# Layer 0 of a four-layer attention kernel: weights normalised while they are turned, another order and form of its loads, and doubled products for the first maxima

**Profiler page.** How to read it: one execution, slowest core, us unless ns; L and a number is a source line. 1 busy time by engine, 2 the same in 40 slices (tenths; PEclk the granted TensorE clock), 3 DMA queues, 4 the chain that set the end, 5 groups by cost and what they waited for, 6 DMA issues and landing times.

```text
span 995.8 us, 22621 instructions
## 1 busy us (share of the span) xinstructions
PE 842.1 (85%) x9699; PEld 517.0 (52%) x9699; DVE 579.9 (58%) x1081; ACT 455.9 (46%) x630; POOL 474.5 (48%) x337
## 2 busy tenths in 40 slices
PE   4665379797799999998898999999879689999996
PEld 1343254453266666664542666666545246666663
DVE  1532257656777777641657776665354666676642
ACT  1221123260255555564542666666455246666662
POOL 3313250565647777730335365662524337788500
PEclk9775679899699999999996999999999979999997
DMA  5443730100202222260202034226320113342300
GB/s 166 112 135 122 225 132 0 27 22 12 66 2 79 80 79 49 51 200 32 48 1 77 22 96 119 50 48 237 126 47 1 47 63 110 110 118 64 72 2 10
DMA packets 33276, 76.18 MB, mean 76 GB/s; under 512 B 5688, under 2 KB 18072, under 8 KB 32536
## 3 DMA queue, kind: packets, MB, share of 16 engines
q1 hardware_dynamic: 33176, 74.73, 26.1%
HBM read 46.78 MB, written 0.28 MB: 47 GB/s over the span
## 4 chain that ended last, share of the span: by engine, by line
PE 58%; DVE 27%; DMA 5%; ACT 3%; SPq 3%; issue 2%; POOL 2%; DVEq 0%; POOLq 0%
DVE partmax L1346 17%; PE ps L760 10%; PE ps L432 6%; PE ps L749 6%; DMA ctx<-in_ctxT 5%; PE ps L434 4%; PE ps L433 4%; PE ps L717 4%; PE ps L764 3%; PE ps L777 2%; PE ps L542 2%; PE ps L868 1%; PE ps L724 1%; PE ps L468 1%; PE ps L594 1%
## 5 line engine op out<-in xcount | busy, mean ns | idle before, releaser
L1346 DVE TENSOR_REDUCE partmax<-ps 128x1 f32<-128x500 f32 x504 | 305.8, 672 | 92.5 <-PE ps L717 92.4
L1048 ACT ACTIVATE probT<-ps 125x896 f32<-125x896 f32 x288 | 249.1, 915 | 171.5 <-PE ps L749 171.3
L717 PE MATMUL ps<-kh,qsh 64*128 64x500 f16 (+1 forms) x504 | 152.0, 408 | 13.1 <-DVE partmax L1346 12.4
L749 PE MATMUL ps<-qdst,kst 97*125 97x224 f16 x1152 | 138.9, 264 | 3.8 <-issue 3.5
L749 PEld LDWEIGHTS ps<-qdst,kst 97*125 97x125 f16 x1152 | 122.3, 139 | 24.4 <-issue 9.6
L760 PE MATMUL ps<-probT,val 125*32 125x168 f32 x2304 | 128.8, 312 | 0.3
L717 PEld LDWEIGHTS ps<-kh,qsh 64*128 64x128 f16 (+1 forms) x504 | 38.1, 94 | 94.4 <-DVE partmax L1346 55.8
L764 PE MATMUL ps<-probT,val 125*32 125x56 f32 x2304 | 85.4, 213 | 0.0
L764 PEld LDWEIGHTS ps<-probT,val 125*32 125x32 f32 x2304 | 78.1, 110 | 6.8
L1574 POOL TENSOR_TENSOR qsl<-mask,ql 128x896 f16<-128x896 f16 x24 | 45.8, 1908 | 65.8 <-ACT probT L987 65.8
L1521 POOL TENSOR_TENSOR kh<-krot 128x500 f16<-128x500 f32 x24 | 29.9, 1245 | 96.0 <-DVE krot L1340 96.0
(11 more groups left out here) (274 smaller groups left out, 1438.7 us busy)
## 6 DMA issues: line engine op xcount, KB each, us to landing
ctx<-in_ctxT SPq DMA_DIRECT2D x32, 750.0 KB, 5.5
kst<-kh SPq DMA_DIRECT2D x192, 93.8 KB, 2.2
kst<-kl SPq DMA_DIRECT2D x96, 93.8 KB, 2.2
val<-in_ctxN SPq DMA_DIRECT2D x8, 750.0 KB
ropek<-context_rstd SPq DMA_DIRECT2D x8, 750.0 KB, 6.6
wb<-in_w SPq DMA_DIRECT2D x1, 2053.5 KB, 16.0
wa<-in_w SPq DMA_DIRECT2D x1, 1932.0 KB, 15.8
wb<-in_w SPq DMA_DIRECT2D x1, 1611.5 KB, 7.0
```

Of the source, the lines that this page charges most:

```text
L717: mm(ps[:, ring(r), 0:NC], rows, kh[n.parity][dims, chunk * NC:(chunk + 1) * NC], start=True, stop=True).then_inc(m_sum, 1)
L749: last = mm(ps[0:KP, 2 * (kt % 2) + j // 2, (j % 2) * GQ:(j % 2 + 1) * GQ], kst[e][:, j, kt * KP:(kt + 1) * KP], qdst[e][:, j, :, :].rearr ...
L1048: A(probT[:, kt % PTS, :].rearrange("p (s c) -> p s c", s=2), ps[0:KP, 2 * (kt % 2):2 * (kt % 2) + 2, 0:2 * GQ], ACT.Exp, scale=SCALE).the ...
L1346: nc.vector.tensor_reduce(partmax[:, u * CH + chunk:u * CH + chunk + 1], ps[:, 8 - RING + r % RING, 0:NC], AX.X, ALU.max).then_inc(m_read, 1)
```

**Starting point.**

| what | value |
|---|---|
| median of three runs | 996.75 us |
| profiled execution, its own time | 997.6 us |
| its span | 995.8 us |
| TensorE busy, share of the span | 842.1 us, 85% |
| VectorE / ScalarE / GpSimd busy | 579.9 / 455.9 / 474.5 us |
| granted TensorE clock, mean | 0.921 |
| granted clock, 71 to 86 us / 86 to 101 us | 0.57 / 0.63 |
| granted clock, 250 to 255 us / 260 to 265 us | 1.00 / 0.50 |
| loads, 71 to 86 us: share of the DMA engines, rate | 0.67, 223 GB/s |
| loads, 86 to 101 us: share, rate | 0.24, 67 GB/s |
| DMA packets under 2 KB, of 33276 | 18072 |

**Reference program.**

```python
# layer 0 (B=8, T=56, H=128, context 8 x 1500 x 128)
nx = _layer_norm(x, ln_gamma, ln_beta)
q, k, v = nx @ Wq, prototype_bank @ Wk, prototype_bank @ Wv
scores = einsum('bth,bph->btp', q, k) * H ** (-0.5)
weights = softmax(scores, axis=-1)
evidence = einsum('btp,bph->bth', weights, v)
combined = concatenate([nx, evidence, anchor], axis=-1)
router_probs = softmax(combined @ router_W + router_b)
# experts and gate on combined, out projection, residual
# layers 1, 2, 3: self attention, cross attention to the same context
# (16 heads of 8), feed forward
```

**Modification.** Three things change. In layer 0 ScalarE's exponential also gives the row sums; VectorE inverts them and scales an identity matrix with them, and the weights are turned by a product with that diagonal instead of by a transpose. The column of ones, VectorE's division and one of two products that add up fall away. The rows then lie contiguous in their buffer and one plain load fills it. The statistics of a batch are taken one batch later. In the queue the columns of the next batch are issued ahead of the rows of this one; layer 0's weights come in three parts after the rows of batches 3, 4 and 5, and layer 1's weights come after the loop. In the layers behind, the product of each first maximum is issued twice into the same bank.

```diff
-        ctxn = [... [:, 0:KT * (P + 1)].rearrange("p (t c) -> p t c", c=P + 1) for v in val]
+        ctxn = [... [:, 0:KT * P].rearrange("p (t c) -> p t c", c=P) for v in val]
...
-                sp.dma_start(ctxn[n.parity][:, :, 0:P], rows).then_inc(ctxn_loaded[n.parity], 16)
-            for i in range(2):
-                load0_context(Batch(i))
-                load0_rows(Batch(i))
-            for i in range(2, NB):
-                load0_context(Batch(i))
+                flat = ctxn[n.parity].rearrange("p t c -> p (t c)")
+                sp.dma_start(flat, ctxN[:, batch_columns(n, KT * P)]).then_inc(ctxn_loaded[n.parity], 16)
+            load0_context(Batch(0))
+            for i in range(NB):
+                if i < NB - 1:
+                    load0_context(Batch(i + 1))
                 load0_rows(Batch(i))
-                if i == 4:
-                    sp.dma_start(wa[:, SCORE0:W0[1]], w0[:, SCORE0:]).then_inc(weights_loaded[0], 16)
-                elif i == 6:
-                    sp.dma_start(wb[:, 0:W1[1]], w1).then_inc(weights_loaded[1], 16)
+                if i in THIRDS0:
+                    part = THIRDS0[i]
+                    sp.dma_start(wa[:, part], w0[:, part]).then_inc(weights_loaded[0], 16)
+            sp.dma_start(wb[:, 0:W1[1]], w1).then_inc(weights_loaded[1], 16)
             sp.dma_start(ropek[:], rope).then_inc(small_loaded, 16)
...
 # TensorE: weigh, add_up, turn_weights
-  last = mm(ps[at:at + 32, 7, 360:360 + P + 1], pT0[e][:, t, ...], ctxn[e][:, t, :], ...)
+  last = mm(ps[at:at + 32, 7, 360:360 + P], pT0[e][:, t, ...], ctxn[e][:, t, :], ...)
-  mm(ps[:, 6, 360:360 + NQ], zs[e][:, 0:P], c("row0"), start=True, stop=True)
-  mm(ps[:, 6, 424:424 + NQ], zs[e][:, P:2 * P], c("row0"), start=True, stop=True).then_inc(nd0_ready, 1)
+  mm(ps[:, 6, 360:360 + NQ], zs[e], c("row0"), start=True, stop=True).then_inc(o0_sum, 1)
-  pe.wait_ge(exp0_done, n.count(1, 1))
+  pe.wait_ge(diag0_ready, n.count(1, 1))
-  last = nc.tensor.transpose(ps[0:KP, 6 + t // 6, ...], prob0[n.parity][:, t * KP:(t + 1) * KP], c("ident")[0:NQ, 0:NQ])
+  last = mm(ps[0:KP, 6 + t // 6, ...], prob0[n.parity][:, t * KP:(t + 1) * KP], diag0[n.parity], start=True, stop=True)
...
 # TensorE: max_scores (whole=True for the first maxima of a layer)
-  mm(ps[:, ring(r), 0:NC], rows, kh[...], start=True, stop=True).then_inc(m_sum, 1)
+  for _ in range(2 if whole else 1):
+      last = mm(ps[:, ring(r), 0:NC], rows, kh[...], start=True, stop=True)
+  last.then_inc(m_sum, 1)
...
 # ScalarE
-  A(nd[e], ps[:, 6, 360:360 + 2 * 64]..., ACT.Copy).then_inc(nd_copied, 1)
+  A(obias[:, n.tokens()], ps[:, 6, 360:360 + NQ], ACT.Copy).then_inc(out0_ready, 1)
-  A(prob0[e]..., ACT.Exp, bias=nmax0[:, e:e + 1]).then_inc(exp0_done, 1)
+  A(prob0[e]..., ACT.Exp, bias=nmax0[:, e:e + 1], accum_out=sums0[:, e:e + 1]).then_inc(exp0_done, 1)
...
 # VectorE
+  def inverse_sums(n):
+      e = n.parity
+      dve.wait_ge(exp0_done, n.count(1, 1))
+      step(nc.vector.reciprocal(rinv0[:, e:e + 1], sums0[:, e:e + 1]))
+      ts(diag0[e], c("ident")[0:NQ, 0:NQ], rinv0[:, e:e + 1], None, ALU.mult).then_inc(diag0_ready, 1)
...
+  for i in range(NB):
+      n = Batch(i)
+      largest(n)
+      if i:
+          statistics(n.plus(-1))
+      inverse_sums(n)
+      if i:
+          aggregate(n.plus(-1))
+  statistics(Batch(NB - 1))
+  aggregate(Batch(NB - 1))
```

More of the change, by code:

```diff
@@ L76 @@
 SCORE0 = W0[0]["v"][0]
+THIRDS0 = {3 + i: slice(SCORE0 + i * (W0[1] - SCORE0) // 3, SCORE0 + (i + 1) * (W0[1] - SCORE0) // 3) for i in range(3)}
 MAXIMA = [(0, 0), (0, 4), (0, 1), (0, 5), (0, 3), (0, 2), (0, 6), (1, 0), (1, 4), (1, 3), (1, 1), (1, 5), (1, 2), (1, 6), (2, 3),
@@ L203, in pixart_kernel @@
         osums = sb("osums", [P, NBLK, NT])
-        ctxn = [v[:, :, :].rearrange("p t c -> p (t c)")[:, 0:KT * (P + 1)].rearrange("p (t c) -> p t c", c=P + 1) for v in val]
+        ctxn = [v[:, :, :].rearrange("p t c -> p (t c)")[:, 0:KT * P].rearrange("p (t c) -> p t c", c=P) for v in val]
         flatp = probT[:, :, :].rearrange("p t c -> p (t c)")
@@ L216, in pixart_kernel @@
         flato = osums[:, :, :].rearrange("p i t -> p (i t)")
-        zs = [flato[:, e * 2 * P:(e + 1) * 2 * P] for e in range(2)]
-        rinv0 = flato[:, 4 * P:4 * P + NQ]
-        nd = [flato[:, 5 * P + e * 2 * NQ:5 * P + (e + 1) * 2 * NQ].rearrange("p (i q) -> p i q", q=NQ) for e in range(2)]
+        zs = [flato[:, e * P:(e + 1) * P] for e in range(2)]
+        diag0 = [flato[0:NQ, 2 * P + e * NQ:2 * P + (e + 1) * NQ] for e in range(2)]
+        sums0 = flato[0:NQ, 2 * P + 2 * NQ:2 * P + 2 * NQ + 2]
+        rinv0 = flato[0:NQ, 2 * P + 2 * NQ + 2:2 * P + 2 * NQ + 4]
         logits = osums[:, 0:NE, :]
@@ L268, in pixart_kernel @@
         rstd_loaded = [sem(f"rstd_loaded{e}") for e in range(2)]
[L269 to L272, removed]
+        split0, s0_ready, max0_ready, exp0_done, t0_done, pT0_ready, z0_ready, zs_ready, o0_sum, out0_ready = map(sem, (
+            "split0", "s0_ready", "max0_ready", "exp0_done", "t0_done", "pT0_ready", "z0_ready", "zs_ready", "o0_sum", "out0_ready"))
+        stats0_done, aggr0_done, rstd_ready, rstd_turned, rstd_copied, rstd_stored, diag0_ready = map(sem, (
+            "stats0_done", "aggr0_done", "rstd_ready", "rstd_turned", "rstd_copied", "rstd_stored", "diag0_ready"))
         wc_sum, wc_ready = sem("wc_sum"), sem("wc_ready")
@@ L340, in load0_rows @@
                     sp.wait_ge(stats0_done, n.count(1, -1))
-                rows = ctxN[:, batch_columns(n, KT * P)].rearrange("p (t c) -> p t c", c=P)
-                sp.dma_start(ctxn[n.parity][:, :, 0:P], rows).then_inc(ctxn_loaded[n.parity], 16)
-            for i in range(2):
-                load0_context(Batch(i))
-                load0_rows(Batch(i))
-            for i in range(2, NB):
-                load0_context(Batch(i))
-                load0_rows(Batch(i))
-                if i == 4:
-                    sp.dma_start(wa[:, SCORE0:W0[1]], w0[:, SCORE0:]).then_inc(weights_loaded[0], 16)
-                elif i == 6:
-                    sp.dma_start(wb[:, 0:W1[1]], w1).then_inc(weights_loaded[1], 16)
+                flat = ctxn[n.parity].rearrange("p t c -> p (t c)")
[4 more added lines that the diff above has]
+                    load0_context(Batch(i + 1))
+                load0_rows(Batch(i))
+                if i in THIRDS0:
+                    part = THIRDS0[i]
+                    sp.dma_start(wa[:, part], w0[:, part]).then_inc(weights_loaded[0], 16)
+            sp.dma_start(wb[:, 0:W1[1]], w1).then_inc(weights_loaded[1], 16)
             sp.dma_start(ropek[:], rope).then_inc(small_loaded, 16)
@@ L467, in weigh @@
                             at = 32 * (2 * (t % 2) + half)
-                            last = mm(ps[at:at + 32, 7, 360:360 + P + 1], pT0[e][:, t, 24 * half:24 * half + 32], ctxn[e][:, t, :], start=t < 2, stop=t >= KT - 2)
+                            last = mm(ps[at:at + 32, 7, 360:360 + P], pT0[e][:, t, 24 * half:24 * half + 32], ctxn[e][:, t, :], start=t < 2, stop=t >= KT - 2)
                     last.then_inc(z0_ready, 1)
@@ L474, in add_up @@
                     pe.wait_ge(zs_ready, n.count(1, 1))
-                    mm(ps[:, 6, 360:360 + NQ], zs[e][:, 0:P], c("row0"), start=True, stop=True)
-                    mm(ps[:, 6, 424:424 + NQ], zs[e][:, P:2 * P], c("row0"), start=True, stop=True).then_inc(nd0_ready, 1)
+                    mm(ps[:, 6, 360:360 + NQ], zs[e], c("row0"), start=True, stop=True).then_inc(o0_sum, 1)
                 def turn_weights(n):
-                    pe.wait_ge(exp0_done, n.count(1, 1))
+                    pe.wait_ge(diag0_ready, n.count(1, 1))
                     if n.base:
-                        pe.wait_ge(nd_copied, n.count(1))
+                        pe.wait_ge(out0_ready, n.count(1))
                     mm(ps[0:1, 6, 500:501], ident16[:, 0:1], ident16[:, 0:1], start=True, stop=True)
                     for t in range(KT):
-                        last = nc.tensor.transpose(ps[0:KP, 6 + t // 6, (t % 6) * NQ:(t % 6 + 1) * NQ], prob0[n.parity][:, t * KP:(t + 1) * KP], c("ident")[0:NQ, 0:NQ])
+                        last = mm(ps[0:KP, 6 + t // 6, (t % 6) * NQ:(t % 6 + 1) * NQ], prob0[n.parity][:, t * KP:(t + 1) * KP], diag0[n.parity], start=True, stop=True)
                     last.then_inc(t0_done, 1)
@@ L501, in layer0 @@
                 pe.wait_ge(out0_ready, NB)
-                pe.wait_ge(weights_loaded[0], 16)
+                pe.wait_ge(weights_loaded[0], 16 * len(THIRDS0))
                 mm(bank(2), w(0, "v"), obias[:], start=True, stop=True).then_inc(ev_sum, 1)
@@ L716, in max_scores @@
                 rows = qsh[n.parity][:, :, :].rearrange("p h q -> p (h q)")[dims, u * P:(u + 1) * P]
-                mm(ps[:, ring(r), 0:NC], rows, kh[n.parity][dims, chunk * NC:(chunk + 1) * NC], start=True, stop=True).then_inc(m_sum, 1)
+                for _ in range(2 if whole else 1):
```

(32 more changed lines are left out.)

**Effect.** Run time went down by 3.4%.

The changed kernel takes 963.81 us (median of four runs, 960.29 to 966.03), against 998.78 us of before beside it: ratio 0.9655, interval 0.9620 to 0.9691, or 34.5 us less. Ratios compare fast runs alone and the gains in us are worked out from them, so a gain can differ by about 1 us from the difference of two medians. The profiled spans went from 995.8 to 964.2 us, 31.6 us less.

A forecast was written before the change was run, and what follows sets the result against it. Loads bound layer 0 before, TensorE's own round after; 996.75 less 47 (earlier evidence), 3.5 (VectorE's fills) and 6.5 us (doubled first maxima) gave about 940 us, between 925 and 958 with 8 chances in 10.

The forecast's parts named there:

- Loads bind layer 0 before: Layer 0 before: loads set its end, evidence at 140.31 us, with waits of 11.33 and 11.84 us behind whole weight loads.
- Loads no longer bind after: Layer 0 after: TensorE's own round binds instead; evidence at about 89 us, or 93 with some delay behind the weight thirds.
- TensorE's round of 7.7 us: Layer 0's loop, each batch at full clock: weighing 1.53, turning 3.0, score products about 2, adding up and copy wait 1.2 us.
- half clock only as an extreme: Strongest way to slower: 13.5 us a layer 0 batch, evidence no earlier than about 130 us, about 1001 us; slower by over 1%: 0.02.
- Turning as an ordinary product: Layer 0: turning as a float32 product needs two records per tile instead of one, 3.0 us a batch against 1.51.
- The fills of VectorE: End of layer 0: evidence no longer needs VectorE, so its two fills start earlier and end about 3.5 us sooner against it.
- The stages behind layer 0, put at no change: Layers behind layer 0: the forecast's sum has no term for them except 6.5 us for the doubled first maxima.
- The doubled first maxima: First maxima of three layers: two products keep the clock up, about 2.2 us a layer, 6.5 us in all.

**Why the direction was right and the size was not.**

The forecast was 940 us, and the kernel took 963.81 us, a gain of 34.5 us where 57 were expected. The main cause of the gain is that in layer 0 the columns of the next batch are issued ahead of the rows of this one. TensorE's waits for columns in the loop fell from 39.1 to 2.0 us, and the product that takes the evidence starts at 107.7 us instead of 140.4. With only that order put back the changed kernel took 995.04 us, ratio 0.9967 to the kernel before (0.9930 to 1.0004); the waits came to 23.2 us and the evidence product started at 137.4 us. With the new order and place of the loads alone in the kernel before, it started at 107.5 us, and 975.50 us were taken, 24.3 us less than before.

The step that failed is the length of TensorE's round in layer 0, which the forecast took at full clock: 7.7 us a batch. From one turning to the next it took 9.7 us on the mean, at a granted clock of 0.75. In the profiled spans 31.6 us were gained, 25 fewer than forecast, and 14 of these 25 lie before the evidence.

- **Loads bind layer 0 before: right, with the wrong part in front.** The forecast gave the two waits behind whole weight loads first place. The queue issues in order, and its wait for a free rows buffer also held the columns behind it. Putting the weights back in their old places made the evidence 10.2 us later in the one trace, of the slowest of four runs; the time was 968.00 us, not clearly apart from the changed kernel.
- **Loads no longer bind after: nearly right.** The forecast had TensorE's own round bind, and allowed some 4 us of delay behind the weights; TensorE waited 2.0 us for columns in all. Loads of columns of 13.35 and 14.32 us remain on the chain, beside rounds of TensorE that were nearly as long. With the rows cut into 112 and 13 partitions no load was on the chain from 30 to 105 us, yet the fourth to sixth round, which had ended with a wait for columns, took 29.7 us against 29.8. The evidence product started 6.2 us earlier there, by other rounds at a higher clock, and no gain in time is shown (968.55 us). The loads themselves did differ: the rows fill 125 partitions, and where they load, the share of the DMA engines is 0.32 to 0.33 at 125 to 138 GB/s, against 0.97 at 350 GB/s beside it. Five of 16 engines are 0.31. Cut into 112 and 13 partitions the share was 1.00 in such stretches. The Trainium skill, in "DMA: Bandwidth & Descriptors", section "Why a DMA increments its semaphore by 16 and not by 1", says that a DMA uses the largest number of engines up to 16 that divides the slowest dimension of both sides; for 125 that is five, and the trace agrees with its share of 0.32 to 0.33.
- **TensorE's round of 7.7 us: this step failed.** The one round that ran undisturbed at full clock took 7.9 us, so the sum of products is right; the clock was not full. The first two rounds took 12.3 and 10.7 us, 7.2 us over. The fourth to sixth took 10.2, 9.9 and 9.7 us, 6.1 us over, of which 2.0 are waits for columns and 4.1 slower products. The last turning took 5.28 us in place of 2.82 and the last weighing 2.79 in place of 1.52. Slower products make about 15 us by these rows, and the evidence came at 107.62 us where 93 was forecast. In the page before, the clock in this loop is 0.57 and 0.63 in two stretches, TensorE being idle for part of them; the forecast took it that the clock is full once the loads are out of the way, and priced half clock only as an extreme, 13.5 us in every batch. Why the clock fell stays open. Waits for columns were not needed for it, as it also fell with the rows cut in two, where there were none.
- **Turning as an ordinary product: right.** 2.82 us a batch was measured for the 3.0 us estimated, against 1.51 us as a transpose. It buys the division's absence, but with the new order of loads alone, and the old turning, the evidence was as early. No gain in time is shown for it either: the new order alone took 975.50 us, and with the new turning, whole rows and later statistics added, but each first maximum issued once, it was 979.99 us.
- **The fills of VectorE: mis-sized.** As the evidence no longer needs VectorE, its two buffer fills were to end 3.5 us sooner against it. From the evidence to the end of layer 0 it took 36.3 us before and 34.6 after, 1.7 us less, as TensorE's own products then filled the stretch without a break.
- **The stages behind layer 0, put at no change: missed.** The self attention of layer 1 took 64.03 us against 57.95, at a granted clock of 0.56 and 0.59 in stretches where it had been 0.82 and 1.00. So 6.1 of the 34.3 us that layer 0 gained in the profiled spans were given back: 4.1 by slower products and 1.8 by a longer wait, as one VectorE operation on the chain took 2.92 us in place of 0.64. Why that operation was slower stays open. That earlier evidence sets this off is not shown: with the rows cut in two, and evidence earlier still, this stage took 57.29 us, and with the old order of loads, and evidence at 137.4 us, it took 60.93.
- **The doubled first maxima: right in mechanism, wrong in place.** Alone in the kernel before they gave 4.2 us (1.0 to 7.5), where 6.5 were forecast. During the maxima the clock then stayed at 1.00 where it had fallen to 0.50. The forecast had 2.2 us in each of three layers. In the changed kernel layer 1 gained nothing, as its maxima began at half clock and took 13.1 us in place of 12.4; the stretch behind them fell by 1.0 us in layer 2 and 2.0 us in layer 3. Another 3.7 us were gained at the end of layer 3, far behind the maxima, where the forecast had nothing. That end took 16.4 to 16.5 us in all five profiled kernels with doubled products and 19.6 to 20.1 us in the three without. So in the profiled pair the sum of 6.6 us meets the forecast by luck. With each of these products issued once in the changed kernel the loss was larger: 979.99 us, ratio 0.9813 to before against 0.9655. Why the clock differs so far behind the maxima stays open.

**What to carry to other kernels.**

In a queue that issues in order, look for a wait that stands in front of a load which doesn't need it; moving that load ahead of the wait was worth more here than all other parts of the change. When a wait goes away, price the round that takes its place at the clock that the trace shows in that loop, and not at full clock: here that was 9.7 us a batch in place of 7.7. Beside the length of a load on the chain of waits, read how long the engine behind it stood idle for it: here 0.26 us for a load of 14.32 us. A share of the DMA engines that stays at a simple fraction can mean that a load doesn't spread over all engines, and the number of its partitions is the first thing to look at. Compare stages of unchanged code too before a gain or a loss is put down to the change.

**What the runs showed of the hardware that was not expected.**

- A load of 125 partitions by 6 KB held a third of the DMA engines, 125 to 138 GB/s; cut into 112 and 13 partitions the share was 1.00 at 268 to 297 GB/s in stretches that hold rows. By the packets in the traces a load of rows took 6.1 to 11.4 us, and 3.2 to 4.1 us when cut.
- The issue of a third of the weights took 0.33 us behind whole rows and 9.01 to 11.74 us behind rows in pieces of 512 bytes.
- Without any change in its work, the end of layer 3 took 16.4 us or 19.6 us, by whether the clock stayed at 1.00 or fell to 0.50 in part of it. All five profiled kernels with a second product for each first maximum, the last of them some 170 us earlier, had the shorter end, and all three without it the longer.
